# Gate exponentials of the last two sequences on GpSimd, ScalarE's group loop written out, other orders in the experts

### What does this kernel compute?

```python
# x: (8, 256, 256), 8 sequences; layer 1 is attention without a mask, then layer 2:
def layer_2(x):                      # x = x + layernorm(layer_2(layernorm(x)))
    h = x + attention(layernorm(x))  # 16 heads, rotary, causal
    return h + moe(layernorm(h))

def moe(x):                          # x: tokens x 256, 4 experts, width 256
    raw = softmax(x @ w_gate)                    # tokens x 4
    top_vals, top_idx = top_k(raw, 2)
    w = softmax(top_vals)
    comb = zeros(tokens, 4).at[rows, top_idx].add(w)
    hmid = gelu(einsum('td,edi->tei', x, we1) + be1)
    eout = einsum('tei,eid->ted', hmid, we2) + be2
    return einsum('te,ted->td', comb, eout)
```

### What was edited?

The two exponentials of the gate for sequences 6 and 7 (16 numbers in each of 128 partitions) are no longer ScalarE activations but GpSimd powers, e to the power of the tile, with a constant tile of e as the base; those of sequences 0 to 5 stay on ScalarE. GpSimd's program of the experts is written as one function for each kind of group. ScalarE's device loop over groups 1 and 2 is a Python loop now, so that both groups stand in the program one after the other. On ScalarE, VectorE and TensorE the order of the items changes in `unit_2_last` and `unit_3_first`; on VectorE and TensorE also in `unit_3` and `unit_3_last`, which move single items by one to four places (cut from the diff below, as is the order of the last norm's items). GpSimd's own items keep their order; the two gate powers stand behind the first and the second sum of bias terms of group 0.

```diff
+        e_base = sb("e_base", [2 * NT * NX])
...
+            pool.memset(e_base[:], math.e)
...
 
-            def add_expert_bias(g):
-                for p in range(2):
-                    b = 2 * g + p
-                    pool.wait_ge(base_step, 2 * b + 2)
-                    pool.wait_ge(moe_added, 8 * g + 3 + p)
-                    y_b = y[:, bass.ds(b, 1)].rearrange("p b t e -> p (b t e)")
-                    pool.tensor_tensor(y_b, y_b, base_sum[:, p].rearrange("p t e -> p (t e)"), ALU.add).then_inc(base_added, 1)
-
-            for p in range(2):
-                sum_bias_terms(0, p)
-            with pool.Fori(0, NB // 2 - 1) as g:
-                add_expert_bias(g)
-                for p in range(2):
-                    sum_bias_terms(g + 1, p)
-                    ln_power(5 * NB + 2 * g + p, p)
-            add_expert_bias(NB // 2 - 1)
-            ln_power(6 * NB - 2, 0)
-            for t in range(NT):
+            def add_bias_to(g, p):
+                b = 2 * g + p
+                pool.wait_ge(base_step, 2 * b + 2)
+                pool.wait_ge(moe_added, 8 * g + 3 + p)
+                y_b = y[:, bass.ds(b, 1)].rearrange("p b t e -> p (b t e)")
+                pool.tensor_tensor(y_b, y_b, base_sum[:, p].rearrange("p t e -> p (t e)"), ALU.add).then_inc(base_added, 1)
+
+            def gate_power(k):
+
+                pool.wait_ge(gate_step, GATE_STEPS + GATE_EXP_STEPS[k])
+                src, dst = (gate[n][:, GATE_TILES[1]].rearrange("p t x -> p (t x)") for n in (0, k + 1))
+                pool.tensor_tensor(dst, e_base[:], src, ALU.pow).then_inc(gate_exp, 1)
+
+            def tile_rstd(t):
                 pool.wait_ge(last_var, t + 1)
                 pool.tensor_tensor(rstd[1][:, t:t + 1], var_eps[1][:, t:t + 1], minus_half[:, 0:1], ALU.pow).then_inc(tile_power, 1)
+
+            def unit_3_first(U):
+
+                sum_bias_terms(U, 0)
+                gate_power(0)
+                sum_bias_terms(U, 1)
+                gate_power(1)
+                add_bias_to(U, 0)
+                add_bias_to(U, 1)
+
+            def unit_3(U):
+
+                sum_bias_terms(U, 0)
+                ln_power(5 * NB + 2 * U - 2, 0)
+                sum_bias_terms(U, 1)
+                ln_power(5 * NB + 2 * U - 1, 1)
+                add_bias_to(U, 0)
+                add_bias_to(U, 1)
+
+            def unit_3_last(U):
+
+                sum_bias_terms(U, 0)
+                ln_power(5 * NB + 2 * U - 2, 0)
+                sum_bias_terms(U, 1)
+                ln_power(5 * NB + 2 * U - 1, 1)
+                add_bias_to(U, 0)
+                add_bias_to(U, 1)
+                ln_power(5 * NB + 2 * U, 0)
+                tile_rstd(0)
+                tile_rstd(1)
+
+            unit_3_first(0)
+            with pool.Fori(1, NB // 2 - 1) as g:
+                unit_3(g)
+            unit_3_last(NB // 2 - 1)
 
 
         @block.scalar
@@ -700,10 +734,10 @@
                                               scale=gate[0][:, bass.ds(NT * b + t, 1), e])
                 last.then_inc(terms_done, 1)
 
-            def gate_exp_of(part, k):
-
-                tiles = GATE_TILES[part]
-                act.wait_ge(gate_step, GATE_STEPS * part + GATE_EXP_STEPS[k])
+            def gate_exp_of(k):
+
+                tiles = GATE_TILES[0]
+                act.wait_ge(gate_step, GATE_EXP_STEPS[k])
                 act.activation(gate[k + 1][:, tiles], gate[0][:, tiles], ACT.Exp).then_inc(gate_exp, 1)
 
             def unit_3_first(U):
@@ -711,14 +745,12 @@
                 gelu(U, 2)
                 make_bias_terms(U, 0)
                 gelu(U, 3)
+                xT_out(3 * NB - 1, NB - 1, 1)
                 gelu(U, 4)
-                xT_out(3 * NB - 1, NB - 1, 1)
+                make_bias_terms(U, 1)
                 gelu(U, 5)
-                make_bias_terms(U, 1)
-                gate_exp_of(1, 0)
                 gelu(U, 6)
                 gelu(U, 7)
-                gate_exp_of(1, 1)
 
             def unit_3(U):
 
@@ -906,13 +938,13 @@
                 exp_head(U, 0, 1)
                 exp_head(U, 1, 1)
                 copy_probsT(U, 0, 1)
-                gate_exp_of(0, 0)
+                gate_exp_of(0)
+                exp_head(U, 2, 1)
                 copy_probsT(U, 1, 1)
-                exp_head(U, 2, 1)
                 exp_head(U, 3, 1)
                 o_high(U, 0, 1, heads)
-                gate_exp_of(0, 1)
                 copy_probsT(U, 2, 1)
+                gate_exp_of(1)
                 copy_probsT(U, 3, 1)
                 gelu(0, 0)
                 o_high(U, 1, 1, heads)
@@ -960,7 +992,7 @@
             unit_2_last(2 * UL - 1, 3 * NB - 2, NB - 2)
 
             unit_3_first(0)
-            with act.Fori(1, NB // 2 - 1) as g:
+            for g in range(1, NB // 2 - 1):
                 unit_3(g)
             act.wait_ge(comb_ready, 2)
             unit_3(NB // 2 - 1)
@@ -1289,21 +1321,21 @@
 
                 gelu_low(U, 2)
                 add_expert_to(U, 0, 0)
+                copy_logits(NB - 1)
+                make_gate(1, 0)
                 gelu_low(U, 3)
-                copy_logits(NB - 1)
                 xT_low(3 * NB - 1, NB - 1)
+                make_gate(1, 1)
                 gelu_low(U, 4)
-                make_gate(1, 0)
+                add_expert_to(U, 0, 1)
                 gelu_low(U, 5)
-                add_expert_to(U, 0, 1)
                 add_expert_to(U, 1, 0)
+                gelu_low(U, 6)
+                make_gate(1, 2)
+                gelu_low(U, 7)
                 add_expert_to(U, 1, 1)
-                make_gate(1, 1)
-                gelu_low(U, 6)
+                make_gate(1, 3)
                 add_expert_to(U, 2, 0)
-                gelu_low(U, 7)
-                make_gate(1, 2)
-                make_gate(1, 3)
                 add_expert_to(U, 2, 1)
 
             def unit_3(U):
...
@@ -1607,11 +1639,9 @@
 
                 V = U + 1
                 heads = first_head(dve, U)
-                epilogue_2_stats(b)
                 row_max(U, 0, 1)
                 row_max(U, 1, 1)
                 make_gate(0, 0)
-                epilogue_2_mean(b)
                 normalise(U, 0, 1)
                 normalise(U, 1, 1)
                 row_max(U, 2, 1)
@@ -1619,18 +1649,20 @@
                 make_gate(0, 1)
                 normalise(U, 2, 1)
                 normalise(U, 3, 1)
+                o_low(U, 0, 1, heads)
+                epilogue_2_stats(b)
+                epilogue_2_mean(b)
+                make_gate(0, 2)
                 epilogue_2_out(b)
-                o_low(U, 0, 1, heads)
-                make_gate(0, 2)
+                o_low(U, 1, 1, heads)
                 make_gate(0, 3)
                 gelu_low(0, 0)
-                o_low(U, 1, 1, heads)
-                gelu_low(0, 1)
                 add_y(U)
                 epilogue_2_stats(NB - 1)
+                copy_logits(NB - 2)
                 epilogue_2_mean(NB - 1)
+                gelu_low(0, 1)
                 epilogue_2_out(NB - 1)
-                copy_logits(NB - 2)
 
             def first_w_low(lo, hi):
                 dve.wait_ge(w_high_done, hi)
@@ -2145,33 +2177,33 @@
                 scores(U, 1, 1, logits_free)
                 expert_in(0, 0)
                 scores(U, 2, 1)
+                transpose_probs(U, 0, 1)
                 scores(U, 3, 1)
-                transpose_probs(U, 0, 1)
                 transpose_probs(U, 1, 1)
+                expert_in(0, 1)
                 probs_v(U, 0, 1)
                 probs_v(U, 1, 1)
-                expert_in(0, 1)
                 transpose_probs(U, 2, 1)
                 transpose_probs(U, 3, 1)
-                transpose_x(n, U)
                 probs_v(U, 2, 1)
+                out_project(U, 0, w_u)
                 probs_v(U, 3, 1)
-                out_project(U, 0, w_u)
                 out_project(U, 1, w_u)
                 expert_in(0, 2)
+                transpose_x(n, U)
                 out_project(U, 2, w_u)
                 out_project(U, 3, w_u)
 
             def unit_3_first(U):
 
-                expert_out_to(U, 0, 0)
                 gate_logits(NB - 2)
                 expert_in(U, 3)
                 expert_in(U, 4)
+                expert_out_to(U, 0, 0)
                 transpose_x(3 * NB - 1)
                 expert_in(U, 5)
+                gate_logits(NB - 1)
                 expert_out_to(U, 0, 1)
-                gate_logits(NB - 1)
                 expert_in(U, 6)
                 expert_out_to(U, 1, 0)
                 expert_out_to(U, 1, 1)
...
```

More of the change, by code:

```diff
@@ L23 @@
+import math
 from contextlib import ExitStack
@@ L1313, in unit_3 @@
                 final_norm(U - 1, 0, 0)
+                gelu_low(U, 1)
                 final_norm(U - 1, 0, 1)
-                gelu_low(U, 1)
                 final_norm(U - 1, 0, 2)
+                final_norm(U - 1, 0, 3)
                 gelu_low(U, 2)
-                final_norm(U - 1, 0, 3)
+                gelu_low(U, 3)
```

(34 more changed lines are left out.)

### What does the profiler show before the change?

How to read it: one execution, slowest core, us unless ns; L and a number is a source line. 1 busy time by engine, 2 the same in 40 slices (tenths; PEclk the granted TensorE clock), 3 DMA queues, 4 the chain that set the end, 5 groups by cost and what they waited for, 6 DMA issues and landing times.

```text
span 1426.1 us, 32227 instructions
## 1 busy us (share of the span) xinstructions
PE 1383.6 (97%) x9061; PEld 1242.6 (87%) x9061; DVE 1144.5 (80%) x3133; ACT 896.8 (63%) x2461; POOL 407.5 (29%) x507
## 2 busy tenths in 40 slices
PE   5999999999999999999999999999999999999997
PEld 4888888888888888788889999999999998998886
DVE  6877766766766766989899888888888888888778
ACT  4656655655655656666566666666666665667974
POOL 3434333333333333555531111111111111111455
PEclk9999999999999999999999999999999999999999
DMA  4121111111111111222244444444444444442002
GB/s 148 55 78 60 66 68 52 64 68 51 64 69 51 63 69 59 82 74 81 87 122 132 132 132 133 132 132 132 133 132 132 131 132 124 124 121 67 12 30 67
DMA packets 77557, 130.54 MB, mean 92 GB/s; under 512 B 10928, under 2 KB 17360, under 8 KB 77520
## 3 DMA queue, kind: packets, MB, share of 16 engines
q1 hardware_dynamic: 77376, 130.00, 29.8%
q10 hardware_dynamic: 144, 0.07, 0.0%
HBM read 26.22 MB, written 4.19 MB: 21 GB/s over the span
## 4 chain that ended last, share of the span: by engine, by line
PE 87%; ACT 4%; DVE 3%; issue 3%; DMA 1%; POOL 1%; SPq 0%; ACTq 0%; DVEq 0%; POOLq 0%
PE ps_proj L1752 23%; PE ps_proj L1719 12%; PE ps_y L1841 12%; PE ps_o L1828 8%; PE ps_s L1801 7%; PE ps_tr L1815 7%; PE ps_o L1830 6%; PE ps_s L1797 6%; PE ps_tr L1769 4%; PE ps_proj L1883 1%; DMA y<-in_weights 1%; PE ps_s L1855 1%; ACT xT_full L669 1%; ACT scratch L681 0%; ACT probs L634 0%
## 5 line engine op out<-in xcount | busy, mean ns | idle before, releaser
L1073 DVE TENSOR_SCALAR probs<-probs,inv_sum 128x256 f32<-128x256 f32 (+1 forms) x512 | 168.1, 371 | 9.1
L634 ACT ACTIVATE probs<-probs,neg_max 128x128 f32<-128x128 f32 (+1 forms) x256 | 114.1, 452 | 93.2 <-DVE neg_max L1062 93.2
L1841 PE MATMUL ps_y<-w_high,oT_high 128*128 128x256 f32 (+1 forms) x512 | 155.7, 304 | 2.3 <-DVE oT_low L1085 1.8
L1828 PE MATMUL ps_o<-probsT,v 128*128 128x256 f32 x512 | 153.7, 382 | 3.9 <-ACT probsT L614 2.7
L1719 PE MATMUL ps_proj<-xq_high,w_high 128*128 128x256 f32 x512 | 156.9, 306 | 0.0
L398 POOL CAST w_high<-w_stage (+1 forms) x64 | 39.1, 611 | 403.4 <-DMA w_stage<-in_weights 403.4
L1719 PE MATMUL ps_proj<-xq_low,w_high 128*128 128x256 f32 x512 | 144.8, 283 | 0.0
L1719 PE MATMUL ps_proj<-xq_high,w_low 128*128 128x256 f32 x512 | 144.6, 282 | 0.0
L1841 PE MATMUL ps_y<-w_low,oT_high 128*128 128x256 f32 (+1 forms) x512 | 143.7, 281 | 0.0
L1841 PE MATMUL ps_y<-w_high,oT_low 128*128 128x256 f32 (+1 forms) x512 | 143.6, 280 | 0.0
L428 POOL TENSOR_TENSOR meansq<-sumsq,eps_sum 128x4 f32<-128x4 f32 x128 | 28.0, 219 | 390.6 <-DVE sumsq L1015 390.6
(11 more groups left out here) (219 smaller groups left out, 4299.5 us busy)
## 6 DMA issues: line engine op xcount, KB each, us to landing
w_stage<-in_weights SPq DMA_DIRECT2D x64, 256.0 KB, 2.6
scratch<-rot_a SPq DMA_DIRECT2D x128, 128.0 KB, 2.3
base_sum<-rot_b SPq DMA_DIRECT2D x128, 128.0 KB, 2.3
xq_high<-xT_high SPq DMA_DIRECT2D x63, 256.0 KB, 2.3
xq_low<-xT_low SPq DMA_DIRECT2D x63, 256.0 KB, 2.4
xv_high<-xT_high SPq DMA_DIRECT2D x63, 256.0 KB, 2.3
xv_low<-xT_low SPq DMA_DIRECT2D x63, 256.0 KB, 2.4
res<-in_x SPq DMA_DIRECT2D x14, 256.0 KB, 2.7
```

The lines of the kernel that those rows point to most:

```text
L634: last = act.activation(probs[:, h, t, 0:n], src, ACT.Exp, scale=1.0 if layer == 0 else -1.0, bias=neg_max[:, h, t:t + 1], accum_out=row_s ...
L1073: last = dve.tensor_scalar(probs[:, h, t, 0:n], probs[:, h, t, 0:n], inv_sum[:, h, t:t + 1], None, ALU.mult)
L1828: pe.matmul(ps_o[:, base:base + T], v[:, 0, h * D:(h + 1) * D], probsT[:, h % 2, 0], start=True, stop=(layer == 1))
L1841: last = pe.matmul(ps_y[:, t * E:(t + 1) * E], oT_part[a][:, h, t * P:(t + 1) * P], w_cols(base, 6 + h // 2, (h % 2) * E, E, w), start=(h ...
```

### How long did it take before?

| | us |
|---|---|
| median of 3 runs | 1426.9 |
| profiled execution, its time | 1427.93 |
| profiled execution, span of the trace | 1426.1 |
| TensorE matmul busy | 1383.6 (97%) |
| VectorE busy | 1144.5 (80%) |
| ScalarE busy | 896.8 (63%) |
| GpSimd busy | 407.5 (29%) |
| TensorE busy in 1340 to 1350 us | 7.13 of 10.00 |
| granted TensorE clock in 1340 to 1350 us, 1350 to 1360 us | 0.76, 0.90 |
| granted TensorE clock from 1240 to 1340 us | 1.00 |

### What happened to the run time?

Change in run time: -0.33%.

The changed kernel takes 1421.93 us (median of 7 runs, 1420.92 to 1425.55) against 1427.05 us (7 runs). The ratio is 0.9967, 95% interval 0.9957 to 0.9977: faster, by 5.1 us in the medians. The profiled execution took 1423.48 us (span 1421.7 us), so the two traces differ by 4.4 us only.

A forecast was written before the change was run, and what follows sets the result against it. The prediction took TensorE, busy almost all the time in the experts, as the bound: 4.3 us of stops plus 3.0 us of slow clock, less 0.7 us for powers, gave 6.6 us gained: 1420.3 us, range 1417.0 to 1425.0 us.

The forecast's parts named there:

- The sum behind it: In the experts: 4.3 us of TensorE stops plus 3.0 us of slow clock, less 0.7 us for powers, 6.6 us gained.
- 7.3 us on the loads' going: Experts, TensorE: 4.3 us of stops on ScalarE's gelus plus 3.0 us of lower clock, both to go.
- 0.7 us for GpSimd's powers: Experts: deduction for two 16-column powers, estimated at 2.7 us each, as VectorE's gate items may wait and delay low parts.
- the stops on VectorE's low parts: TensorE's waits in the experts for VectorE's low parts, 1.3 us in all, left as they are.
- the stops of 1.0 and 0.4 us: TensorE's stops in the looped group's second pass, behind two loads and at the next gelu; rest of the 4.3 us.
- the stop of 2.9 us: TensorE's longest stop in the experts, waiting for a ScalarE gelu made late by table loads of 1.28 us.
- both loads of each pass go because the groups are written out: ScalarE's looped group: writing it out removes both loads of each pass; seven loads go with the exponentials, 9.0 us of ScalarE.
- The worst case that was named: Experts: VectorE stands behind both powers, 5.4 us reach TensorE, clock falls by 3 us: about 1428 us, 1430 with a further gap.
- The 3.0 us of slow clock that go with the stop: Behind TensorE's 2.9 us stop, 18 matmuls took 7.17 us against 4.13 us at full clock; 3.0 us go with the stop.

### Why the time was right and its reason was not

**The time.** 1420.3 us was forecast and 1421.9 us measured, 6.6 us of gain against 5.1, within the range. The sum behind it did not hold, and that the time did is in part luck. The forecast put 7.3 us on the loads' going and took off 0.7 us for GpSimd's powers; in the trace the powers' stop and the slow matmuls behind it took 4.7 us. What made up for a part of this stood in no term: the stops on VectorE's low parts, which the forecast counted at 1.3 us (they were 1.6 us) and left as they were, fell by 1.2 us behind group 0.

**The main cause.** The new orders bring the gain. The whole change took 1421.9 us (ratio 0.9967); without its new orders, with the powers and the written-out groups alone, 1426.3 us (0.9997); the new orders alone, with every table load left in place, 1422.2 us (0.9971). Of the orders, those of VectorE and TensorE in groups 1 to 3, put alone into the kernel before, took 1422.7 us (0.9970), and those up to the end of group 0 alone 1426.0 us (0.9993). In groups 1 and 2 TensorE hands ScalarE its last `expert_in` three `expert_out_to` earlier. Counted from TensorE's restart behind its first stop, ScalarE came to that gelu after 13.5 us, against 16.3 us in the old order with the clock at 1.00 in both. The table loads behind it are then hidden, and the stops of 1.0 and 0.4 us in group 2 go; the stops on VectorE's low parts fell from 1.6 to 0.4 us. The forecast had left the low parts "as they are" and given these orders nothing. That is the step that failed first. In the changed kernel the experts' groups have no load left to hide; there the orders cut the low parts of groups 2 and 3 from 1.7 to 0.4 us and the stop behind the powers from 4.2 to 2.9 us.

**The forecast's 7.3 us: seven loads go, and the stops and the slow clock behind them go too.** Seven did go (eight before, one after, each 1.28 us). The Trainium skill, page "ScalarE: Activation LUTs", section "What ACT_TABLE_LOAD costs", gives about 1283 ns for a load, and the trace of the kernel before has 1283 ns as the mean of its eight; the drain of about 1380 ns that the page adds does not show here, for a load began 0.02 us after the end of the activation ahead of it (1365.18 + 0.63 = 1365.81, start 1365.83), and an activation 0.01 us after the end of its load (1332.32 + 1.28 = 1333.60, start 1333.61). But the loads' going is no gain of its own beside the new orders: with these orders and eight loads the kernel took 1422.2 us, with five 1421.1 us, with one load and the powers 1421.9 us, all with intervals that overlap. With the old orders it is one: cutting three loads by the written-out groups alone gave 1420.9 us. The powers then gave that back: with them, and the old orders, it was 1426.3 us. Written-out groups and late orders share the stops of 1.0 and 0.4 us in group 2, which can be had once; beyond these the first halved the stop of 2.9 us, and the second cut the low parts. What the two give together without the other orders and the powers was not measured. The sum had counted a stop as a price of the loads where it was also a price of the order.

**The forecast that both loads of each pass go because the groups are written out.** Wrong as a reason. With the device loop put back into the changed kernel there was still no load in it (1423.2 us, ratio 0.9970). The loads in the loop came from the exponential ahead of it; either removing that or writing out the loop takes loads away.

**The price against it: 0.7 us for GpSimd's powers, estimated at 2.7 us each.** The place was right, the size not, and the 0.7 us came from no row. A power on 16 columns took 3.4 us. VectorE stood 2.2 us for the first, its next items ran slow beside GpSimd's sums, and TensorE stopped for 2.9 us with 1.8 us of slow matmuls behind, 4.7 us in that trace. One gate item placed later gave 1419.3 us, with the stop at 1.5 us and the clock at 1.00. The worst case that was named, the powers' 5.4 us passed on to TensorE, came in size, with the old orders, but in another way: written-out groups without powers took 1420.9 us, with powers 1426.3 us. VectorE did not stand behind a power there; its wait was 4.1 us, for a bias addition behind the second power in GpSimd's queue; moving it ahead of that power gave 1423.4 us.

**The 3.0 us of slow clock that go with the stop.** That price was read from one execution. A stop of 2.9 us had 3.0 us of slow matmuls behind it in the kernel before, 1.8 us in the changed one, and none in the changed kernel with its device loop kept and in the kernel before with the late orders alone (granted clock 1.00). It is no fixed term, and the execution that it was read from was a long one of its kernel: it took 1427.9 us at a mean granted clock of 0.994. Of the 72 runs of the kernel before that were taken beside the experiments, 48 had a mean clock of 0.996 or 0.997 and took 1426.3 us on average, and 12 had 0.993 or 0.994 and took 1428.2 us.

**What stays open.** Which of the late orders gave the low parts' 1.2 us was not taken apart, and the changed kernel was not run without its late orders, so their share is shown for the kernel before alone. The effect of the clock on the median is open too, as the profile shows one execution of each kernel. It does not make the whole gain: at a mean clock of 0.996 the kernel before took 1426.4 us on average (24 runs) and the one with the late orders alone 1422.5 us (7 runs). But the stops that the late orders took away come to 2.5 us, and the rest of those 3.9 us is not explained.

### What carries over to other kernels?

When one engine is late, look at two things before pricing its extra work: when it was handed its last item, and what it does before the next is due. Two repairs can take away the same stop, and then their gains do not add up, so try each alone. Work moved to an idle engine also moves into that engine's queue: check what stands behind it in order, and who waits for that; a table-switching function ahead of a device loop can put loads into each pass of it.

### What did the runs show of the hardware?

- GpSimd's power took 0.76 us on 2 columns (mean of 47 before), 1.04 us on 4 and 3.4 us on 16: more than the line through the first two gives (2.7 us), so such a slope is no bound.
- A subtraction of 512 columns on VectorE took 0.68 us beside a GpSimd power and 1.63 us beside GpSimd's sums of 512 columns; one subtraction of 16 columns took 1.02 us there, where the same line took 0.21 us on 48 columns with no such sum beside it. The Trainium skill, page "GPSIMD Engine Reference", section "1. Specifications", says that the two share their SBUF interfaces, with contention for VectorE's instructions with two SBUF inputs; beside the sums the rows agree, but beside the power the same subtraction, with two SBUF inputs, ran at its usual time.
- Stops of equal length (2.9 us) left the granted clock at 1.00 in two kernels' traces and let it fall in two others, to 0.76 and 0.88 in the lowest 10 us slice.
- An exponential ahead of ScalarE's device loop went with two table loads in each of its two passes; without it the same loop had none.
